# One wait less on ScalarE: the loads of w0 ahead of its first copy

## The diff under test

One statement is taken out: the wait of ScalarE for the second part of w0 (the larger one, with the biases) ahead of `leave_hidden0(0)`. Nothing else is changed.

```diff
--- before.py
+++ after.py
@@ -668,7 +668,6 @@
                 act.wait_ge(w1_loaded[half], 16)
                 act.activation(w1_hi[:, some, :], w1s[:, some, :], ACT.Copy).then_inc(w1_hi_ready, 1)
 
-            act.wait_ge(w0_loaded[1], 16)
             leave_hidden0(0)
             for i in range(chunks):
                 if i == 0:
```

## The computation

```python
for i, (W, b) in enumerate(zip(Ws, bs)):       # O = 128, 128, 1
    O = W.shape[0]; H = h.shape[1]
    z = jnp.einsum('bhd,bmd,ohm->bod', h, x, W.reshape(O, H, F))
    z = jax.nn.relu(z + b[None, :, None])
    if i < n_layers - 1:
        half = O // 2
        h, direct = (z[:, :half, :], z[:, half:, :])
    else:
        direct = z
    directs.append(direct)
return jnp.sum(jnp.concatenate(directs, axis=1), axis=-1)
```

## Baseline

| | us |
|---|---|
| three runs, median (lowest to highest) | 510.37 (510.04 to 510.75) |
| the profiled execution, its own time | 510.65 |
| its span in the profile | 508.8 |
| TensorE busy | 499.6 (98%) |
| GpSimd busy | 480.0 (94%) |
| VectorE busy | 477.1 (94%) |
| ScalarE busy | 395.8 (78%) |

### Its profile

The page is one execution under the profiler, slowest core; times in us unless marked ns, Lnnn a source line. Parts: engine busy times, 40 slices in busy tenths (PEclk is TensorE's granted clock), DMA queues, the critical chain, the costliest instruction groups (busy, mean ns, idle before and its releaser), DMA issues.

```text
span 508.8 us, 6043 instructions
## 1 busy us (share of the span) xinstructions
PE 499.6 (98%) x1982; PEld 362.2 (71%) x1982; DVE 477.1 (94%) x440; ACT 395.8 (78%) x477; POOL 480.0 (94%) x167
## 2 busy tenths in 40 slices
PE   8999999999999999999999999999999999999996
PEld 6456777777777777777777777777777777777774
DVE  3889999999999999999999999999999999999882
ACT  0768887969778797887969788796987879788861
POOL 0698999999999999999999999999999999999992
PEclk9999999999999999999999999999999999999998
DMA  8998898798898978898788889879889898897600
GB/s 307 416 378 324 339 339 318 277 324 319 288 354 287 325 303 302 331 323 334 287 323 290 300 336 346 310 264 321 325 289 351 304 316 303 310 329 289 232 15 22
DMA packets 23646, 153.32 MB, mean 301 GB/s; under 512 B 2688, under 2 KB 4864, under 8 KB 7488
## 3 DMA queue, kind: packets, MB, share of 16 engines
q1 hardware_dynamic: 23616, 152.94, 81.7%
HBM read 152.67 MB, written 0.26 MB: 301 GB/s over the span
## 4 chain that ended last, share of the span: by engine, by line
PE 89%; DMA 6%; ACT 1%; POOL 1%; SPq 1%; DVE 1%; issue 0%; DVEq 0%; ACTq 0%
PE acc L289 20%; PE acc L306 18%; PE acc L294 18%; PE acc L295 17%; PE acc L300 4%; PE acc L299 4%; PE acc L302 4%; DMA xo<-in_x_other 3%; PE u L343 3%; DMA xn<-in_x_near 2%; POOL lo L586 1%; PE acc L368 1%; ACT hi L596 1%; DVE prod L410 0%; SPq L228 0%
## 5 line engine op out<-in xcount | busy, mean ns | idle before, releaser
L586 POOL TENSOR_TENSOR lo<-prod,hi 128x1536 fp32r<-128x1536 f32 (+2 forms) x158 | 474.0, 3114 | 3.2 <-ACT hi L596 3.2
L596 ACT ACTIVATE hi<-prod 128x1536 fp32r<-128x1536 f32 (+2 forms) x158 | 205.8, 1303 | 37.8 <-DVE prod L410 36.7
L294 PE MATMUL acc<-hi,w_hi 128*128 128x512 f32 x407 | 211.5, 520 | 0.0
L410 DVE TENSOR_TENSOR prod<-xo,h 128x1536 f32<-128x1536 f32 (+1 forms) x96 | 186.1, 1938 | 2.0 <-PE acc L306 0.9
L295 PE MATMUL acc<-hi,w_lo 128*128 128x512 f32 x407 | 159.7, 392 | 0.0
L306 PE MATMUL acc<-lo,w_hi 128*128 128x512 f32 x407 | 119.3, 392 | 2.0 <-POOL lo L586 2.0
L294 PEld LDWEIGHTS acc<-hi,w_hi 128*128 128x128 f32 x407 | 76.4, 188 | 42.9 <-issue 25.2
L295 PEld LDWEIGHTS acc<-hi,w_lo 128*128 128x128 f32 x407 | 76.6, 188 | 42.2 <-issue 30.5
L289 PE MATMUL acc<-prod,w1s 128*128 128x512 f32 x204 | 104.3, 596 | 0.8 <-POOL w_lo L580 0.5
L306 PEld LDWEIGHTS acc<-lo,w_hi 128*128 128x128 f32 x407 | 76.2, 188 | 20.1 <-POOL lo L586 3.3
L410 DVE TENSOR_TENSOR prod<-xn,shared 128x2048 f32<-128x2048 f32 x30 | 68.3, 2278 | 1.7 <-issue 1.7
(11 more groups left out here) (54 smaller groups left out, 323.6 us busy)
## 6 DMA issues: line engine op xcount, KB each, us to landing
xo<-in_x_other SPq DMA_DIRECT2D x96, 1024.0 KB, 5.2
xn<-in_x_near SPq DMA_DIRECT2D x30, 1280.0 KB, 5.5
xp<-in_x_pair SPq DMA_DIRECT2D x15, 384.0 KB, 8.0
xt<-in_x_cols SPq DMA_DIRECT2D x16, 128.0 KB, 7.8
xn<-in_x_near SPq DMA_DIRECT2D x2, 768.0 KB, 6.7
xn<-in_x_near SPq DMA_DIRECT2D x2, 512.0 KB, 7.2
w1s<-in_w SPq DMA_DIRECT2D x2, 512.0 KB, 11.2
w_small<-in_w SPq DMA_DIRECT2D x1, 547.5 KB, 5.5
```

Source lines behind the costliest of these rows:

```text
L294: pe.matmul(acc[:, :], w_hi[t], hi[j][:, t, :], start=False, stop=False)
L410: dve.tensor_tensor(prod[:, place(j), 0:whole, :], fields[:, 0:whole, :], by.unsqueeze(1).broadcast_to([P, whole, CHUNK]), ALU.mult).then_ ...
L586: pool.tensor_tensor(lo[j][:, some, :], prod[:, place(j), some, :], hi[j][:, some, :].bitcast(F32), ALU.subtract).then_inc(lo_ready, 1)
L596: act.activation(hi[j][:, some, :], prod[:, place(j), some, :], ACT.Copy).then_inc(hi_ready, 1)
```

## On the chip

Run time stayed within half a per cent, up by 0.27%.

| | before | after |
|---|---|---|
| median, us (8 runs each) | 510.43 | 511.76 |
| lowest to highest, us | 510.04 to 510.75 | 511.27 to 512.80 |
| span of the profiled execution, us | 508.8 | 510.0 |
| its own time, us | 510.65 | 511.79 |

The ratio is 1.0027, with a 95% interval of 1.0017 to 1.0037: slower by 1.3 us, a small loss but a clear one. The range of the prediction ended at 511.0 us. Of all executions in this document one, of a later kernel, took 1584.02 us, and its ratio leaves it out.

A forecast was written before the change was run, and what follows sets the result against it. The prediction took the opening's chain through transfers, reaching TensorE at 51.89 us, as the bound. The gain summed to 0, with perhaps 0.2 us of leak: 510.37 - 0.2 = 510.2 us, range 509.2 to 511.0 us.

The forecast's parts named there:

- The wait by itself is worth tens of nanoseconds: ScalarE near 12.9 us: the removed wait was over long before; its semaphore record at line 621 lasts 17 ns.
- The table load may run at the start (60%), and VectorE's first product begin at 14.75 us: ScalarE's 1.28 us load moves into idle time, copies begin near 12.95 us, VectorE's first product gains 0.85 us from 15.60 us.
- The gain ends at the load that VectorE waits for: VectorE's product at 22.91 us waits for an opening load; the next load's issue at 27.66 us hangs on it.
- The loads, the low parts on GpSimd and TensorE's first piece on the chain do not move, so the sum is 0 in either case: Load landing at 39.96 us, GpSimd at 44.82 us, TensorE at 51.89 us stay; sum 0, perhaps 0.2 us of leak.
- The strongest way to slower: Opening: refills issued 0.85 us earlier share DMA engines, delaying needed loads as much, 511.2 us; slower by over 0.2%: 0.07.

The follow-up runs named there:

- a later kernel: The kernel before, both waits kept, with GpSimd's low part of w0 moved one operation later: 512.02 us over 10 runs, ratio 1.0027; the profiled run took 1584.02 us.
- the table load alone: The kernel before with both waits, plus a one-column copy ahead of them on ScalarE that brings the table load to the start: 511.88 us, ratio 1.0026.
- the swap and the change: The changed kernel (one wait, early table load) with GpSimd's low part of w0 moved one operation later: 510.57 us, ratio 0.9995 to the kernel before.

## Review

### Why the prediction missed

The cause of the slowdown, shown by the runs: taking out the wait brought ScalarE's table load from 12.95 us to 0.73 us; that made GpSimd 0.85 us earlier at about 31 us; and VectorE's small subtraction of a 32x256 piece of w0 (both inputs in SBUF) then began inside a 2.39 us operation of GpSimd and took 1.86 us in place of 0.47 us. VectorE was 1.47 us late behind it and stayed 1.12 us late, and the kernel takes 1.3 us more (511.76 against 510.43 us, ratio 1.0027, 1.0017 to 1.0037). With the subtraction's first input put into PSUM and the change kept, it took 0.42 us and the kernel 510.38 us (ratio 1.0000). With the change left out and GpSimd's operation moved across the subtraction instead, the kernel took 512.02 us (ratio 1.0027).

Point by point:

- *The wait by itself is worth tens of nanoseconds.* Nothing speaks against it: with both waits kept and the table load brought to the start by a copy of one column, the kernel took 511.88 us (ratio 1.0026), as with the change. Tens of nanoseconds are below what these runs can tell.
- *The table load may run at the start (60%), and VectorE's first product begin at 14.75 us.* It did; the product began at 14.72 us. What gave this away was one semaphore record at the place where two waits met: with two waits, the load stood behind it, and with one it stood ahead. The Trainium skill, ScalarE: Activation LUTs, section What ACT_TABLE_LOAD costs, gives about 1283 ns for the load itself, and the traces agree (1.28 us before and after).
- *The gain ends at the load that VectorE waits for.* Borne out for VectorE up to 31.6 us: the product that waits for a load stands at 22.91 and 22.97 us, the next load is issued at 27.66 and 27.74 us, and ScalarE's copy that needs it starts at 40.06 and 39.59 us. With the subtraction's input in PSUM, early and late table load gave 510.38 and 510.23 us.
- *The loads, the low parts on GpSimd and TensorE's first piece on the chain do not move, so the sum is 0 in either case.* This is the step that failed. GpSimd's first low part on that chain stayed (44.82 and 44.96 us), but the second moved from 48.33 to 48.87 us and TensorE's piece from 51.89 to 52.42 us. The prediction followed the chain of the kernel before, and took each engine on it to be pinned if its releaser was pinned. But GpSimd was not pinned between 16 and 32 us: it ran 0.85 to 1.01 us earlier. Between VectorE's pinned start at 31.6 us and its later products stood an instruction whose duration depends on where GpSimd is. It was 0.47 us long in the kernel before and not on the chain, so it had no row and no term. The chain of the changed kernel runs through it.
- *The strongest way to slower: refills issued early share the transfers and delay a needed load, 511.2 us.* The sign was that of the result, the mechanism was not: the needed load landed no later (ScalarE's copy that waits for it began at 39.59 us, 40.06 us before), and the kernel with the PSUM operand, whose first refill is issued as early (16.99 us, against 17.03 us with the change and 17.92 us before), lost nothing.

The duration follows one pattern in five traces. The small subtraction ended 0.27 to 0.28 us behind the GpSimd operation that it met: 32.04 behind 31.77 us (before), 33.51 behind 33.24 us (the change), 33.55 behind 33.27 us (the table load alone), 33.79 behind 33.52 us (GpSimd's operations swapped, without the change), and 32.35 behind 32.07 us (the swap and the change). With an operand in PSUM it took 0.42 us beside a running GpSimd operation, twice. How long it takes with both inputs in SBUF and GpSimd idle, no run shows: it met a GpSimd operation in every such trace.

This is what the Trainium skill states in SBUF — State Buffer, section SBUF: two separate sides: VectorE and GpSimd share a pair of ports, an operation of VectorE with two SBUF inputs needs it against a GpSimd operation that reads SBUF, and whichever starts first keeps it for its whole length. By that rule, the trace of before agrees in both directions: VectorE waited for GpSimd up to 31.77 us, and the next GpSimd operation took 2.62 us in place of 2.39 us.

How much of the delay reaches the end was read from the traces alone. VectorE's 1.47 us became 1.12 us against the kernel before, because in that trace ScalarE's needed load landed at 39.96 us and VectorE waited for it (0.27 us idle ahead of 42.16 us). In the trace with the subtraction's input in PSUM and the change kept the load landed at 39.56 us, there was no such wait, and against that trace the changed kernel was 1.51 us late at 43.28 us and at 51.13 us. So the delay was not made good; the trace of the kernel before had a small delay of its own. GpSimd, which works almost without a gap from 45 us on, was 0.54 us late at 48.87 us and 1.13 us late at 484.37 us against the kernel before, and 0.95 and 1.37 us late against the trace with the input in PSUM (47.92 and 483.00 us). So against the latter 0.95 of 1.37 us was in place when the opening ended; where the rest came from stays open. Which of the two waits the single semaphore record had carried was not tried.

### What to carry to other kernels

Before an engine that is "off the critical path" is moved earlier, list the VectorE operations with both inputs in SBUF and see which GpSimd operation each will meet. Here the subtraction then lasted for the rest of that operation plus about 0.3 us, in place of 0.42 us, and in the trace this showed as a longer instruction, not as idle time with a releaser. One operand in PSUM took the hold-up away. A removed wait can move the first table load of ScalarE, so read its place from the trace, and then follow what each engine behind it does, not only the chain of the kernel before.

### What the runs showed of the hardware that was not expected

- A 32x256 subtraction that takes 0.42 us with one operand in PSUM took 0.91, 1.86, 1.89 and 2.30 us with both in SBUF, by how much of a 2.4 us GpSimd operation was left when it began.
- The hold-up goes both ways: GpSimd's next operation behind the VectorE subtraction was 0.2 us longer (2.62 against 2.39 us; 1.24 against 1.02 us for the 128x384 one).
- A table load that was 1.28 us long and directly ahead of the first copies on the way to VectorE was worth nothing that could be measured: 510.23 us with it late, 510.38 us with it early.
